# Attention pair sums moved from TensorE to Pool, VectorE and DMAs, and a new last projection

**Trace summary.** One profiled execution on the slowest core, in us unless ns is written; L12 is line 12 of the kernel. 1 busy time (PEld: TensorE's weight loads), 2 busy tenths in 40 slices (PEclk: granted clock), 3 DMA queues, 4 the chain that ended last, 5 costly groups with the idle time before them and its releaser, 6 DMA issues.

```text
span 222.7 us, 3804 instructions; the slowest of 8 cores (219.7 to 222.7 us)
## 1 busy us (share of the span) xinstructions
PE 202.2 (91%) x1274; PEld 70.3 (32%) x1274; DVE 179.7 (81%) x244; ACT 162.9 (73%) x337; POOL 53.1 (24%) x137
## 2 busy tenths in 40 slices
PE   7877869997999999999999999999999999968775
PEld 7553622453222232232222322322232233212133
DVE  4898798788999989989998999899989989902012
ACT  3264732237888979888988889798879888898950
POOL 1792130646212211121212122121112121221000
PEclk9996999999999999999999999999999999999985
DMA  5913639810033121404030000000000000000001
GB/s 131 285 34 64 202 90 303 225 40 1 6 106 61 46 65 47 106 6 106 7 103 1 1 6 0 1 3 1 1 3 3 0 1 3 1 0 6 0 0 47
DMA packets 12281, 11.77 MB, mean 53 GB/s; under 512 B 2342, under 2 KB 11526, under 8 KB 12262
## 3 DMA queue, kind: packets, MB, share of 16 engines
q1 hardware_dynamic: 11238, 11.42, 19.2%
q0 software_dynamic: 1024, 0.11, 0.4%
HBM read 7.02 MB, written 4.19 MB: 50 GB/s over the span
## 4 chain that ended last, share of the span: by engine, by line
PE 76%; ACT 7%; DVE 6%; DMA 5%; issue 4%; SPq 1%; ACTq 0%; DVEq 0%
PE psO L893 28%; PE psE L875 22%; PE psM L801 12%; PE psE L823 4%; ACT probs L701 3%; PE psE L845 3%; DMA x<-in_x 3%; DVE xn L466 2%; DVE pmax L544 2%; PE psO L852 1%; DMA k_slots<-parts 1%; DMA kM<-k_slots 1%; ACT x L690 1%; PE psM L744 1%; PE psE L753 1%
## 5 line engine op out<-in xcount | busy, mean ns | idle before, releaser
L544 DVE TENSOR_REDUCE pmax<-psM 128x1 f32<-128x1024 f32 x128 | 150.7, 1219 | 11.8 <-PE psM L801 10.8
L701 ACT ACTIVATE probs<-psE 128x512 f32<-128x512 f32 x244 | 127.4, 604 | 14.1 <-PE psE L875 11.5
L893 PE MATMUL psO<-probs,v_aug 128*30 128x512 f32 x512 | 68.1, 603 | 6.3 <-ACT probs L701 3.5
L875 PE MATMUL psE<-qM,kM 51*128 51x512 bf16 x244 | 71.6, 382 | 1.7 <-ACT probs L701 0.5
L801 PE MATMUL psM<-kM,qM 48*128 48x512 bf16 x256 | 62.3, 383 | 3.1 <-DVE pmax L544 2.2
L875 PEld LDWEIGHTS psE<-qM,kM 51*128 51x128 bf16 x244 | 17.8, 94 | 64.3 <-ACT probs L701 56.0
L419 POOL DMA_DIRECT2D qM<-m_rows x32 | 18.0, 564 | 58.9 <-ACT m_rows L680 57.0
L801 PEld LDWEIGHTS psM<-kM,qM 48*128 48x128 bf16 x256 | 14.3, 93 | 25.7 <-DVE pmax L544 16.1
L893 PEld LDWEIGHTS psO<-probs,v_aug 128*30 128x30 f32 x512 | 10.1, 106 | 23.4 <-issue 13.5
L402 POOL CAST m_parts<-rowmax 128x4 bf16<-128x4 f32 x16 | 3.0, 186 | 58.5 <-DVE rowmax L550 58.5
L665 ACT ACTIVATE hs<-psE,w_ffn 128x512 f32<-128x512 f32 x6 | 4.0, 686 | 9.2 <-PE psE L845 6.5
(11 more groups left out here) (109 smaller groups left out, 151.9 us busy)
## 6 DMA issues: line engine op xcount, KB each, us to landing
kM<-k_slots SPq DMA_DIRECT2D x32, 96.0 KB, 2.9
qM<-q_slots SPq DMA_DIRECT2D x16, 96.0 KB, 3.0
k_slots<-parts SPq DMA_DIRECT2D x4, 336.0 KB, 3.9
x<-in_x SPq DMA_DIRECT2D x4, 256.0 KB, 4.6
k_slots<-parts SPq DMA_DIRECT2D x4, 224.0 KB, 3.9
w_ffn<-in_w_ffn SPq DMA_DIRECT2D x1, 834.0 KB, 7.8
qM<-m_rows POOLq DMA_DIRECT2D x32, 3.0 KB, 1.7
k_slots<-parts SPq DMA_DIRECT2D x4, 112.0 KB, 4.4
```

The costliest lines, as they stand in the source:

```text
L544: dve.tensor_reduce(pmax[:, h % 2, qt, c:c + 1], psM[:, slot_of["max", m], :, :], AX.XY, ALU.max).then_inc(m_done, 1)
L701: act.activation(probs[:, n % NPB, :], ring(("scores", n)), ACT.Exp).then_inc(exp_done, 1)
L875: pe.matmul(ring(("scores", n)), kM[rows, h, s * P:(s + 1) * P], qM[rows, h, :], start=True, stop=True).then_inc(scores_ready, 1)
L893: mm = pe.matmul(psO[32 * g:32 * g + VROWS, :], v_aug[:, key_tile(s, n % 2), h // 2, w0:w0 + VROWS], probs[:, n % NPB, :], start=first, st ...
```

**Timings so far.**

- measured, median of 3: 224.35 us (223.82 to 224.82)
- profiled execution, own time: 224.45 us
- its span, slowest core: 222.7 us (all cores 219.7 to 222.7)
- granted clock, by core: 0.977 to 0.990
- busy: PE, DVE, ACT, POOL: 202.2, 179.7, 162.9, 53.1 us
- period of the last steps (two steps, without / with sums): 2.07 / 2.62 us
- evictions of the sums on ScalarE (L685): 14, mean 189 ns
- granted clock from 215 to 222 us: 0.56

**Computes.**

```python
q = split_heads(xn @ q_w.T + q_b) / sqrt(8)
k = split_heads(xn @ k_w.T + k_b)
v = split_heads(xn @ v_w.T + v_b)
attn = softmax(einsum('bhqd,bhkd->bhqk', q, k))
ctx = einsum('bhqk,bhkd->bhqd', attn, v)          # 2048 keys
attention = merge_heads(ctx) @ out_w.T + out_b
# mixture: top 2 of 8 experts, a shared 128-512-128 relu network with a rank-16 addition per expert
```

**Modification.** The sums of a pair are no longer matmuls. For pairs 0 to 5 Pool copies groups 1 and 3 to the partitions of groups 0 and 2, adds, and adds the two results; for pair 6 VectorE does the same. Three DMAs then lay each pair's numerators and denominators out as rows of `num` and `den` (the denominators repeated over 8 rows), so that seven pairs form one tile of features by tokens. VectorE divides, multiplies and adds the value bias there once, and the projection of these seven pairs is put into steps 125 and 127 and behind the last products. The last pair is projected straight from its four saved groups with a padded weight `end_w` (two heads' projected numerators, and their denominators as two more columns: 258 columns), and VectorE scales each head per token with the reciprocal and adds. The second half of the output is stored by ScalarE's queue. Saved pairs now take turns in two buffers.

```diff
+A_AT = {NSTEP - 3: (0, 1), NSTEP - 1: (1, 3)}
...
+            def place_heads(p):
+                sp.wait_ge(sums_ready, p + 1)
+                if p == PAIRS - 2:
+                    sp.wait_ge(pads_set, 2)
+                done = heads_placed[p % 2]
+                for e in range(2):
+                    r, c = 2 * DH * p + DH * e, V0 + VW * e
+                    sp.dma_start(num[r:r + DH, :], sums[p % 2][c:c + DH, :]).then_inc(done, 16)
+                ones = sums[p % 2][V0 + DH:VROWS:VW, :].unsqueeze(1).broadcast_to([2, DH, TQ])
+                sp.dma_start(den[2 * DH * p:2 * DH * (p + 1), :], ones).then_inc(done, 16)
...
+            def sum_groups(p):
+                src, out = acc[p % 2], sums[p % 2]
+                pool.wait_ge(acc_saved, p + 1)
+                if p >= 1:
+                    pool.wait_ge(sums_ready, p)
+                pool.tensor_copy(group(moved[0], 0), group(src, 1)).then_inc(moved_done, 1)
+                pool.tensor_copy(group(moved[1], 2), group(src, 3)).then_inc(moved_done, 1)
+                pool.wait_ge(moved_done, 2 * p + 2)
+                pool.tensor_tensor(group(moved[0], 0), group(src, 0), group(moved[0], 0), ALU.add).then_inc(sums_step, 1)
+                pool.tensor_tensor(group(moved[1], 0), group(src, 2), group(moved[1], 2), ALU.add).then_inc(sums_step, 1)
+                pool.wait_ge(sums_step, 2 * p + 2)
+                if p >= 2:
+                    pool.wait_ge(heads_placed[p % 2], 16 * 3 * (p // 2))
+                pool.tensor_tensor(out[:], group(moved[0], 0), group(moved[1], 0), ALU.add).then_inc(sums_ready, 1)
...
             for h in range(2, H):
                 cut(h)
                 send_rows(h)
...
+                if h % 2 and 3 <= h < H - 1:
+                    sum_groups((h - 3) // 2)
...
+            dve.reciprocal(den, den).then_inc(den_ready, 1)
+            dve.wait_ge(den_ready, 1)
+            dve.tensor_tensor(ctxA, num, den, ALU.mult).then_inc(ctxA_step, 1)
+            dve.wait_ge(ctxA_step, 1)
+            dve.tensor_scalar(ctxA, ctxA, vb, None, ALU.add).then_inc(ctxA_ready, 1)
...
+            for j in range(GT):
+                dve.wait_ge(last_projected, j + 1)
+                dve.reciprocal(r_last[:, j, :], last_bank[j][:, 2 * D:2 * D + 2]).then_inc(r_ready, 1)
...
+                dve.scalar_tensor_tensor(out=out_part[:, j, :], in0=last_bank[j][:, 0:D], scalar=r_last[:, j, 0:1],
+                                         in1=y_sum[:, j, :], op0=ALU.mult, op1=ALU.add).then_inc(part_ready, 1)
...
+                dve.scalar_tensor_tensor(out=out_tok[:, j, :], in0=last_bank[j][:, D:2 * D], scalar=r_last[:, j, 1:2],
+                                         in1=out_part[:, j, :], op0=ALU.mult, op1=ALU.add).then_inc(out_ready, 1)
...
-                    if sums_at(t) is not None:
-                        p, i = sums_at(t)
-                        take_bank(("sums", (p, i)))
-                        pe.wait_ge(acc_saved, p + 1)
-                        pair_sums(p, sums_of(ring(("sums", (p, i))), slice(0, GT)), tiles[i])
                     scores(2 * t + 1)
...
+                if t in A_AT:
+                    project_pairs(*A_AT[t])
             products(NSTEP // 2 - 1)
...
+            project_pairs(3, GT)
+            pe.wait_ge(loaded["w_end"], 16)
+            for j in range(GT):
+                if j % 2 == 0:
+                    pe.wait_ge(last_saved, j // 2 + 1)
+                pe.matmul(last_bank[j][:, 0:2 * D + 2], acc[(PAIRS - 1) % 2][:, j * P:(j + 1) * P], end_w, start=True,
+                          stop=True).then_inc(last_projected, 1)
```

More of the change, by code:

```diff
@@ L72 @@
 Y_STEP = 1
-SUMS_AT = (5, 7)
 TAIL = NSTEP - STEPS - LEAD + 2
-FILL = 0
+A_AT = {NSTEP - 3: (0, 1), NSTEP - 1: (1, 3)}
 PV_LAG = 2
@@ L92 @@
     "w_ffn": (("wi", F), ("lora_B", F), ("wo", FC * D), ("bi", FC), ("out_w", D)),
+    "w_end": (("end_w", 2 * D + 2),),
     "w_rows": (("gate_b", E), ("bo", D), ("out_b", D)),
@@ L115, in due_at @@
     return t >= PV_LAG + 1 and (t - PV_LAG) % 2 == 1
-def sums_at(t):
-    h, s = divmod(t, STEPS)
-    return (h // 2 - 1, SUMS_AT.index(s)) if h and h % 2 == 0 and s in SUMS_AT else None
 def ring_order():
@@ L127, in ring_order @@
     for t in range(NSTEP):
-        order.append((t, ("scores", 2 * t)))
-        if sums_at(t) is not None:
-            order.append((t, ("sums", sums_at(t))))
-        order.append((t, ("scores", 2 * t + 1)))
+        order += [(t, 2 * t), (t, 2 * t + 1)]
     used, bank_of, after = {b: -1 for b in range(NEB)}, {}, {}
-    for k, (t, entry) in enumerate(order):
+    for k, (t, n) in enumerate(order):
         if t == TAIL:
@@ L137, in ring_order @@
         b = min(used, key=lambda c: (used[c], c))
-        bank_of[entry], after[entry] = b, order[used[b]][1] if used[b] >= 0 else None
+        bank_of[n], after[n] = b, order[used[b]][1] if used[b] >= 0 else None
         used[b] = k
@@ L164, in program @@
         wi, lora_b, bi, out_w = (weight(n) for n in ("wi", "lora_B", "bi", "out_w"))
+        end_w = weight("end_w")
         wo = weight("wo").rearrange("p (f d) -> p f d", f=FC)
         gate_row, bo_row, ob_row = (weight(n) for n in ("gate_b", "bo", "out_b"))
-        sel, sel2 = sb("sel", [P, PW]), sb("sel2", [P, 2, PW])
         wqs, qbs = sb("wqs", [P, D]), sb("qbs", [P, 1])
@@ L195, in program @@
         probs = sb("probs", [P, NPB, TQ])
-        acc = [x[:, i * GT:(i + 1) * GT, :].rearrange("p k d -> p (k d)") for i in range(NG)] + [rest[:, i, :] for i in range(NG)]
-        ctx_sum, rden = sb("ctx_sum", [P, GT, H * VW]), sb("rden", [P, GT, H])
-        ctx_tok, ctxT, out_tok = (xn[:, i * GT:(i + 1) * GT, :] for i in range(3))
+        quads = [x[:, i * GT:(i + 1) * GT, :].rearrange("p k d -> p (k d)") for i in range(NG)]
+        acc, moved = quads[2:], quads[:2]
+        sums = [sb(f"sums{i}", [VROWS, TQ]) for i in range(2)]
+        num, den, ctxA = rest[:, 0, :], rest[:, 1, :], rest[:, 2, :]
+        y_sum, out_part, out_tok = (xn[:, i * GT:(i + 1) * GT, :] for i in range(3))
+        r_last = sb("r_last", [P, GT, 2])
         psM, psE, psO = ps("psM", [P, 2, 2, G]), ps("psE", [P, NEB, G]), ps("psO", [P, TQ])
@@ L219, in program @@
             sem(n) for n in ("m_ready", "m_done", "rowmax_ready", "cut_step", "cut_ready"))
-        visited, summed, sums_read, m_rows_ready = sem("visited"), sem("summed"), sem("sums_read"), sem("m_rows_ready")
+        visited, m_rows_ready = sem("visited"), sem("m_rows_ready")
+        moved_done, sums_step, sums_ready = sem("moved_done"), sem("sums_step"), sem("sums_ready")
+        heads_placed = [sem(f"heads_placed{i}") for i in range(2)]
         rows_loaded = [sem(f"rows_loaded{i}") for i in range(2)]
         scores_ready, exp_done, pv_done, acc_saved = sem("scores_ready"), sem("exp_done"), sem("pv_done"), sem("acc_saved")
-        rden_ready, ctx_ready, ctx_turned, projected, out_ready, out_stored = (
-            sem(n) for n in ("rden_ready", "ctx_ready", "ctx_turned", "projected", "out_ready", "out_stored"))
-        last_saved, ctx_copied = sem("last_saved"), [sem(f"ctx_copied{i}") for i in range(2)]
+        den_ready, ctxA_step, ctxA_ready = sem("den_ready"), sem("ctxA_step"), sem("ctxA_ready")
+        pads_set, projected, y_summed = sem("pads_set"), sem("projected"), sem("y_summed")
+        last_saved, last_projected, r_ready, part_ready = (sem(n) for n in ("last_saved", "last_projected", "r_ready", "part_ready"))
+        out_ready, out_stored = sem("out_ready"), sem("out_stored")
         fill_turns, step_turns = turns()
@@ L243, in program @@
         queries = [slice(i * TQ // 2, (i + 1) * TQ // 2) for i in range(2)]
-        ctx_bank, out_bank = ([b.rearrange("p (j d) -> p j d", j=GT) for b in banks]
-                              for banks in ([psM[:, 1, i, :] for i in range(2)], [psE[:, 1 + i, :] for i in range(2)]))
+        out_bank = [psM[:, 0, i, :].rearrange("p (j d) -> p j d", j=GT) for i in range(2)]
+        last_bank = [psE[:, i, :] for i in range(NEB)] + [psM[:, 1, 0, :]]
         EXPERTS = [("base", 1), ("fill", "am0"), ("fill", "am1"), ("low_rank", 0), ("low_rank", 1), ("base", 2), ("low_rank", 2),
@@ L251, in program, with ring @@
         bank_of, bank_after = ring_order()
-        def ring(entry):
-            b = bank_of[entry]
+        def ring(n):
+            b = bank_of[n]
             return psE[:, b, :] if b < NEB else psM[:, 1, b - NEB, :]
-        last_sums = [b[:, 0:GT * PW].rearrange("p (j c) -> p j c", j=GT) for b in (psM[:, 0, 1, :], psE[:, 0, :])]
-        def sums_of(b, js):
-            return b[:, 0:GT * PW].rearrange("p (j c) -> p j c", j=GT)[:, js, :]
         def rows_at(h):
@@ L267, in rows_at, with group @@
             return psO[32 * g:32 * g + V0, 0:P]
+        def group(t, g):
+            return t[32 * g:32 * g + VROWS, :]
         block = ctx.enter_context(nc.Block())
@@ L332, in _, with load_pair @@
                 store(g, 1)
-            for l in range(1, len(LOADS)):
```

(121 more changed lines are left out.)

**Estimate beforehand.** The prediction took VectorE to bound the kernel until its last maximum. Its terms summed as 224.35 - 7.6 - 1.1 + 0.4 - 1.7 = 214.35, say 214.4 us, range 212.3 to 218.5.

**Effect.** Faster: a run takes 3.4% less time than it did.

The changed kernel takes 216.83 us (median of 4 runs, 216.37 to 217.75), the kernel before 224.34 us (223.82 to 224.82). The ratio is 0.9659, with a 95% interval of 0.9622 to 0.9697: 3.4% faster, 7.5 us. The forecast was 214.4 us, range 212.3 to 218.5. Now and then an execution of any kernel is some per cent slower, with one or more cores far behind the others; the medians and ratios here leave such executions out.

The account below looks back on a forecast made before the run.

Parts of the forecast that it names:

- The predicted way of the harm: In the steps, pair sums delay TensorE and, through ScalarE's eviction, the score bank, so VectorE idles 7.6 us.
- VectorE's waits in the steps: Between 60 and 190 us, 18 waits for TensorE, three per pair in six pairs, should close: -7.6 us.
- The seventh pair's sums out of the last steps: Behind the maxima, the period grows from 2.07 to 2.62 us in two places; removing these sums gives -1.1 us.
- the three fp32 matmuls of early projections: Put in front of the last products, where TensorE idles about 0.7 us; they cost +0.4 us.
- The end: From the last products' end to the last addition, 5.55 us becomes about 3.9 us: -1.7 us.
- Pool's sums: Six times two copies and three additions, 5.5 us, barely fit Pool's free 6.2 us before the next head's cut.
- The forecast's way to a slower kernel: Pool operations of 1.8 us each make the cut 2.8 us late in six pairs: some 228 us; slower given 0.04.
- The seventh pair's sums and the wide division on VectorE: Before step 125, five operations, three small transfers and a wide division take about 9 us of some 12.

**Why the prediction was right, and where its sum was off.**

The direction and the range held: 216.83 us measured, 214.4 forecast with 212.3 to 218.5 as the range. The main cause is the one forecast: the pair sums' matmuls are gone from TensorE's queue in the steps. With the sums simply left out of the old kernel (old end, nothing put in their place) it took 216.42 us. With only their matmuls kept it took 225.14 us beside 225.44 of the kernel before, and two heads took 20.51 us, as before. With only their evictions left out two heads also took 20.51 us, and with only their place in the ring of score banks kept 19.41 us, as after the change. So 0.55 us of matmuls and their weight loads, twice per pair, cost 1.10 us per pair, with nothing of it hidden. TensorE was busy for 123.7 of the 126 us of these steps before the change, so there was next to no idle time to take them up; the forecast called the steps bound by VectorE, which was busy for 117.1. The predicted way of the harm was partly wrong: the forecast named the eviction on ScalarE and the score bank beside the matmuls, and neither cost anything.

Term by term:

- *VectorE's waits in the steps, forecast -7.6 us.* Measured -6.60 us between the row maxima of head 3 and head 15, on every core. The forecast counted all 18 waits of VectorE for TensorE as the sums'. Six of them, 0.29 us each, come ahead of the sums, just after ScalarE's save of the accumulated products; they are there after the change (1.8 us) and with the sums left out too. That the save causes them is read from the order in the trace, no run left it out. The rows of the kernel before could have shown this: the wait came ahead of the first sum. The waits fell by 5.8 us only, but two heads became 1.10 us shorter, 6.6 over six pairs: the remaining 0.8 us is time that the list of waits does not show, and the distance between row maxima does.
- *The seventh pair's sums out of the last steps and the three fp32 matmuls of early projections into them, forecast -1.1 and +0.4 us.* Measured -1.10 (18.99 to 17.89 us with the sums left out) and +0.19 us (18.08 in the changed kernel). The early projections cost less than forecast, as most of their time fell where TensorE had stood idle.
- *The end, forecast -1.7 us. This is the step that failed.* It went wrong at both of its numbers. The length of the old end came from the slowest core, where the granted clock was 0.50 and the projection took 2.04 us; that end took 6.66 us from the start of the last products, but on the cores that kept 1.00 the projection took 1.13 us and the end 5.40. The Trainium skill, in "TensorE: Matmul & The Clock Gate", section "Wait — 56ns, not 53.3ns?", gives start-to-start times of back-to-back matmuls as the columns over 1.2 GHz or 2.4 GHz; the trace agrees in direction, with a factor of 1.8 here, where each pass also has its own load of weights. The new end was then costed as TensorE's 258-column passes followed by one tile's division and additions, 3.9 us from the end of the last products. The proportion in it is miscounted: eight passes of 258 columns in place of 128 would take 4.1 us where those took 2.04, not 3.4. At full clock the eight passes took 1.98 us (209.56 to 211.54), and the path was another: after TensorE was done at 211.54 us, VectorE worked until 213.76 at 0.85 us per tile, so that the new end took 4.8 us counted in this way. With one of VectorE's three operations per tile left out the end, counted from the start of the last products, fell from 5.85 to 4.30 us, four times 0.39 us, while all the matmuls stayed. The new end takes 5.85 us on all cores, the old one 5.39 to 6.66 with a mean of 5.88. It gained nothing on the mean. It is 0.7 to 0.8 us shorter where the clock had fallen for the whole projection and 0.45 us longer where it had not fallen.
- *Pool's sums, forecast to fit barely between two cuts of row maxima.* They did: the sums took 5.3 us against a forecast of 5.5 and left 0.9 us before TensorE needed the next row maxima. The additions took 1.26 to 1.31 us and the copies 0.60. The Trainium skill, in "GPSIMD Engine Reference", section "2.1 Instruction dispatch", says that Pool's two input streams share one read port; the trace fits that, as the copy with one input took 0.60 us and the addition with two 1.26 us for the same 512 columns; no run shows that the port is the cause. The maxima beside them kept their mean, 1218 ns against 1219. The forecast's way to a slower kernel was real: with 2.5 us of additions more in each sum, the row maxima came too late, TensorE's matmuls stood still for 1.0 us per pair, and the kernel took 223.56 us.
- *The seventh pair's sums and the wide division on VectorE, forecast to be ready in about 9 us of 12.* The saved pair was there at 193.07 us, the divided context at 204.41, and the projection began at 204.88: 11.3 us, only 0.5 us to spare. The reciprocal of 128 x 512 took 3.35 us and the wait for the transfers 3.70 us. The forecast had this step in time, though by luck of a margin that it had put at 3 us.

The stages add up: -6.60 - 0.91 - 0.03 and -0.14 from the start make -7.68 of the -7.70 us by which the mean span fell. Against the forecast sum of -10.0, one us is missing in the steps and 1.7 at the end, and 0.2 came on top in the last steps.

**What to carry to other kernels.**

Count a wait as removable only if it comes after the work that is removed. The distance between two fixed instructions before and after (here the row maxima of every second head) is a better measure than the list of waits, which misses small gaps.

Where TensorE is busy nearly all the time beside the engine that seems to bind, short matmuls can cost their full length, even though some of its weight loads wait for VectorE (0.34 us in two steps). Moving them to an idle engine pays, but a busy share of 39% says nothing about the room: here it was 0.9 us before the next use of Pool's result.

For an end of several engines, price each engine's chain over all tiles and take the longest. Look at more than the slowest core before taking a duration at a fallen clock as the cost.

**What the runs showed of the hardware.**

- A reciprocal on VectorE took 3.35 us for 128 x 512 fp32, against 0.69 us for a multiplication of two such tiles and 0.49 us for the addition of a bias. The small reciprocals of the old end, 2 or 14 columns wide at 159 and 196 ns, gave little hint of it. The Trainium skill, in "VectorE: DVE Perf Modes", section "First, the fixed hardware budget", describes the reciprocal as an iterative divide repeated 8 times on the pipeline's first slices; the measured factor over a multiplication is 4.9.
- The same program's steps repeat to a few hundredths of a us over cores, executions and kernels (two heads: 19.41 or 19.42 us in 32 of 32 cores of four profiled executions: the changed kernel, the one with an addition left out of its end, and the kernel before with the sums left out, with and without their place in the ring), while the start (36.9 to 41.3 us until the first row maxima, one disturbed core aside) and the clock in the end vary.
